# Scheduling an attention loop in blocks of two units, with a second root of 128x2048

**Trace summary.** The page is one execution under the profiler, slowest core; times in us unless marked ns, Lnnn a source line. Parts: engine busy times, 40 slices in busy tenths (PEclk is TensorE's granted clock), DMA queues, the critical chain, the costliest instruction groups (busy, mean ns, idle before and its releaser), DMA issues.

```text
span 2262.1 us, 28590 instructions; the slowest of 8 cores (2252.2 to 2262.1 us)
## 1 busy us (share of the span) xinstructions
PE 1807.8 (80%) x6976; PEld 613.9 (27%) x6976; DVE 1682.6 (74%) x1703; ACT 2061.1 (91%) x2270; POOL 2003.8 (89%) x1094
## 2 busy tenths in 40 slices
PE   4867878788777877788777777787777879998798
PEld 2412222222222222222222222222222222222244
DVE  8757777777777787777777787777777777776565
ACT  3679999999999999999999999999999999999611
POOL 0169999999999999999999999999999999999830
PEclk9979997999999998999899998999899995555799
DMA  6420101010010101010000001010100007000211
GB/s 178 140 48 1 24 1 25 1 24 1 1 25 1 24 1 25 1 24 1 15 10 10 15 1 24 1 24 1 24 1 15 2 1 191 1 0 1 93 71 80
DMA packets 16013, 63.63 MB, mean 28 GB/s; under 512 B 2800, under 2 KB 3184, under 8 KB 14576
## 3 DMA queue, kind: packets, MB, share of 16 engines
q1 hardware_dynamic: 13408, 51.33, 7.9%
q0 software_dynamic: 2448, 10.49, 2.8%
HBM read 50.93 MB, written 8.39 MB: 26 GB/s over the span
## 4 chain that ended last, share of the span: by engine, by line
ACT 47%; issue 33%; PE 13%; DVE 5%; ACTq 1%; POOL 1%; DMA 1%; SPq 0%; DVEq 0%; POOLq 0%
ACT yr L657 23%; ACT yr L668 22%; PE pp L275 3%; PE pS L424 3%; PE pp L447 2%; DVE yr L525 2%; PE pS L333 2%; PE pA L402 1%; ACT sE L678 1%; POOL wr L737 1%; ACTq L652 1%; ACT sq L663 1%; DVE bns L509 1%; PE pS L295 0%; PE pA L285 0%
## 5 line engine op out<-in xcount | busy, mean ns | idle before, releaser
L737 POOL TENSOR_TENSOR wr<-yr 128x1024 bf16<-128x1024 f32 x1024 | 1904.9, 1890 | 60.2 <-ACT yr L668 56.1
L525 DVE SCALAR_TENSOR_TENSOR yr<-yr,pS 128x1024 f32<-128x1024 f32 x1024 | 1249.8, 1221 | 494.7 <-ACT yr L657 486.4
L668 ACT ACTIVATE yr<-yr 128x1024 f32<-128x1024 f32 x1024 | 1112.0, 1086 | 1.0 <-DVE yr L525 1.0
L657 ACT ACTIVATE yr<-pS 128x1024 f32<-128x1024 f32 x1024 | 1072.3, 1047 | 28.7 <-PE pS L333 26.2
L333 PE MATMUL pS<-Qh,Kh 68*128 68x512 bf16 x2048 | 694.7, 424 | 403.1 <-DVE yr L525 385.9
L402 PE MATMUL pA<-wr,Vs 128*128 128x512 bf16 x2048 | 699.2, 427 | 2.2 <-POOL wr L737 2.2
L333 PEld LDWEIGHTS pS<-Qh,Kh 68*128 68x128 bf16 x2048 | 145.5, 99 | 922.7 <-issue 900.1
L402 PEld LDWEIGHTS pA<-wr,Vs 128*128 128x128 bf16 x2048 | 208.4, 106 | 342.8 <-issue 176.3
L275 PE MATMUL pp<-XnT,Wkq 128*128 128x512 bf16 x768 | 236.0, 397 | 2.7 <-ACT XnT L641 2.5
L275 PE MATMUL pp<-XnT,Wvg 128*128 128x512 bf16 x768 | 218.6, 392 | 0.8 <-ACT Vs L626 0.8
L275 PEld LDWEIGHTS pp<-XnT,Wkq 128*128 128x128 bf16 x768 | 76.9, 101 | 101.1 <-issue 19.7
(11 more groups left out here) (55 smaller groups left out, 679.6 us busy)
## 6 DMA issues: line engine op xcount, KB each, us to landing
xst<-x SPq DMA_DIRECT2D x32, 512.0 KB, 4.4
Kh<-st SPq DMA_DIRECT2D x16, 512.0 KB
xt<-x SPq DMA_DIRECT2D x16, 512.0 KB, 13.8
y<-xt SPq DMA_DIRECT2D x16, 512.0 KB, 2.7
Wkq<-w_kq POOLq DMA_DIRECT2D x8, 512.0 KB, 5.2
Wvg<-w_vg POOLq DMA_DIRECT2D x8, 512.0 KB, 5.2
Qh<-st SPq DMA_DIRECT2D x16, 256.0 KB
wffn<-w_ffn SPq DMA_DIRECT2D x1, 4096.0 KB, 23.9
```

Source lines behind the costliest of these rows:

```text
L525: vector.scalar_tensor_tensor(out=yr[:, o:o + 1024], in0=yr[:, o:o + 1024], scalar=0.5 / EPS, in1=pS[u % 2][:], op0=ALU.add, op1=ALU.mult) ...
L657: scalar.activation(out=yr[:, o:o + 1024], in_=pS[u % 2][:], func=AF.Abs_reciprocal_sqrt).then_inc(s_p1, 1)
L668: scalar.activation(out=yr[:, o:o + 1024], in_=yr[:, o:o + 1024], func=AF.Abs_reciprocal_sqrt, bias=EPS * EPS, scale=2.0 * EPS).then_inc(s ...
L737: gpsimd.tensor_tensor(out=wr[u % (2 * YB)][:], in0=yr[:, o:o + 1024], in1=yr[:, o:o + 1024], op=ALU.mult).then_inc(s_sq, 1)
```

**Timings so far.**

- Time, median of 3 runs: 2264.36 us (2261.16 to 2264.57)
- Time of the profiled execution: 2263.88 us
- Its span on the slowest core: 2262.1 us (cores: 2252.2 to 2262.1 us)
- ScalarE (ACT) busy: 2061.1 us, 91% of the span
- GpSimd (POOL) busy: 2003.8 us, 89%
- TensorE (PE) busy: 1807.8 us, 80%
- VectorE (DVE) busy: 1682.6 us, 74%
- 240 us from 870 us on: PE, DVE, ACT, POOL busy: 189.25, 183.78, 237.75, 235.48 us
- Granted TensorE clock, 150 to 1830 us: 0.91 to 0.97
- Granted TensorE clock, 1950 to 2070 us: 0.50

**Task.**

```python
P = X @ W_in + b_in                      # X is the layer norm of x; 16 heads, each with Q, K, V, G of 64
d2 = q2[..., :, None] + k2[..., None, :] - 2.0 * qk
W = (EPS + sqrt(max(d2, 0)))**-2         # EPS = 1e-4
W = W / (EPS + sum(W, axis=-1))
H = G * einsum('hbts,hbse->hbte', W, V)
x = x + H @ W_out + b_out
x = x + einsum('bsi,oi->bso', layernorm(x), sign(weight))
```

**Modification.** All engine programs now run over 512 blocks of two units. ScalarE does the two first roots of a block and then the second root of the block before, as one instruction over 128x2048. VectorE does the two products of a block, and its other work behind them. TensorE places the parts of a projection and the weighted sums between and behind the two scores, four blocks behind. GpSimd does its key squares and transfers between the two squares of a block or behind them, and squares two of the six key parts of a pair of heads in place of three; ScalarE squares four. The tables that say at which unit spliced work is done are written anew for blocks. The waits of `weighted_v` stand in a function of their own, and on VectorE the placing of V comes ahead of the evacuations.

```diff
--- before.py
+++ after.py
@@ -21,14 +21,16 @@
 EPS = 1e-4
 LNEPS = 1e-5
 NU = HEADS * 64
+NB = NU // 2
+BPP = 64
 UPP = 128
 NACC = HEADS * 4
 GPP = 24
 YB = 5
-LAG = 7
+LAGB = 4
 SQD = 2
-B0 = 3
-DRAIN = 48
+B0 = 1
+DRAIN = 24
 VROW = NT * 192
 
 
@@ -207,16 +209,18 @@
             return "G", gi - 12
         return "V", gi - 16
 
-    FIRST = [4 * i for i in range(12)] + [51, 58, 64, 70] + [76, 85, 88, 95, 98, 106, 109, 116]
-    EVAC = [4 * i + 4 for i in range(12)] + [55, 61, 67, 73] + [79, 88, 91, 98, 101, 109, 112, 119]
-    TURN = [82, 91, 94, 101, 104, 112, 115, 122]
-    PLACE = [83, 92, 95, 103, 105, 113, 116, 123]
-    HILO = [81, 82]
+    FIRST = [2 * i for i in range(12)] + [25, 28, 31, 34] + [37, 42, 44, 47, 49, 52, 55, 57]
+    EVAC = [f + 1 for f in FIRST]
+    TURN = [40, 45, 47, 50, 52, 55, 58, 60]
+    PLACE = [40, 45, 47, 50, 53, 55, 58, 61]
+    HILO = [41, 42]
+    SUMS = [24, 25, 27, 28, 30, 31, 33, 34, 36, 37, 39, 40]
+    KSQ = {22: 0, 25: 1, 28: 2, 31: 3, 34: 4, 37: 5}
 
     def bank_of(gi):
         if gi < 12:
             return gi % 2
-        return 1 if gi < 16 else (gi + 1) % 2
+        return 1 if gi in (12, 13, 14, 15, 16, 17, 19, 21, 23) else 0
 
     START = {FIRST[gi]: gi for gi in range(GPP)}
 
...
@@ -363,17 +367,18 @@
             if part == parts - 1:
                 i.then_inc(s_pp, 1)
 
+        def projection(q, j, part):
+            if j in FIRST:
+                gi = FIRST.index(j)
+                if part == 0:
+                    group_start(q, gi)
+                group_part(gi, part, 4)
+            elif j - 1 in FIRST:
+                group_part(FIRST.index(j - 1), 2 + part, 4)
+
         def splice(q, j):
-            for back in range(4):
-                gi = START.get(j - back)
-                if gi is not None:
-                    parts = 4 if gi < 12 else 3
-                    if back == 0:
-                        group_start(q, gi)
-                    if back < parts:
-                        group_part(gi, back, parts)
-            if 48 <= j < 84 and j % 6 < 2:
-                m = 2 * ((j - 48) // 6) + j % 6
+            if j in SUMS:
+                m = SUMS.index(j)
                 if m == 0:
                     tensor.wait_ge(s_ppf, GPP * (q - 1) + 11)
                 tensor.wait_ge(s_ksq, 12 + 6 * (q - 1) + m // 2 + 1)
...
@@ -396,21 +401,40 @@
             if u == 0:
                 tensor.wait_ge(s_hl, 2)
                 tensor.wait_ge(s_ms, 6)
+
+        def weighted_v(u, halves):
+            h, qc, g = unit(u)
+            hp, n = h % 2, u // 16
+            if 0 in halves:
+                weighted_waits(u)
             v = Vs[(h // 2) % 2]
-            for k in range(2):
+            for k in halves:
                 s = 2 * g + k
                 i = tensor.matmul(pA[n % 2][:], v[:, s * 192 + 64 * hp:s * 192 + 64 * hp + 128],
                                   wr[u % (2 * YB)][:, k * 512:(k + 1) * 512],
                                   start=(s == 0), stop=(s == NT - 1))
-            i.then_inc(s_av, 1)
-
-        for u in range(NU + LAG):
-            if u < NU:
-                scores(u)
-                if u // UPP + 1 < NPAIR:
-                    splice(u // UPP + 1, u % UPP - B0)
-            if u >= LAG:
-                weighted_v(u - LAG)
+            if 1 in halves:
+                i.then_inc(s_av, 1)
+
+        for b in range(NB + LAGB):
+            q, j = b // BPP + 1, b % BPP - B0
+            extra = b < NB - BPP
+            late = 2 * (b - LAGB)
+            if b < NB:
+                scores(2 * b)
+            if extra:
+                projection(q, j, 0)
+            if late >= 0:
+                weighted_v(late, (0,))
+            if b < NB:
+                scores(2 * b + 1)
+            if late >= 0:
+                weighted_v(late, (1,))
+            if extra:
+                projection(q, j, 1)
+                splice(q, j)
+            if late >= 0:
+                weighted_v(late + 1, (0, 1))
 
         def out_proj(t):
             if t == 0:
...
@@ -558,14 +582,15 @@
                 vector.wait_ge(s_e0, GPP) if h < 2 else vector.wait_ge(s_ppf, GPP * (h // 2))
                 vector.tensor_tensor(out=gated, in0=acc, in1=gated, op=ALU.mult).then_inc(s_h, 1)
 
-        for u in range(NU + DRAIN):
-            if u < NU:
-                second(u)
-            if u < NU - UPP:
-                splice(u // UPP + 1, u % UPP - B0)
-            k = u - 18 - LAG
-            if k >= 0 and k % 16 in (0, 4, 8) and k // 16 < NACC:
-                normalise(k // 16, (k % 16) // 4)
+        for b in range(NB + DRAIN):
+            if b < NB:
+                second(2 * b)
+                second(2 * b + 1)
+            if b < NB - BPP:
+                splice(b // BPP + 1, b % BPP - B0)
+            k = b - 9 - LAGB
+            if k >= 0 and k % 8 in (0, 2, 4) and k // 8 < NACC:
+                normalise(k // 8, (k % 8) // 2)
 
         def stats(t):
             vector.wait_ge(s_o, t + 1)
@@ -662,10 +687,10 @@
             scalar.wait_ge(s_ksum, 12 * q + 2 * i)
             scalar.activation(out=sq[:], in_=st[:, i * 1024:(i + 1) * 1024], func=AF.Square).then_inc(s_ksq, 1)
 
-        def third(u):
-            scalar.wait_ge(s_p2, u + 1)
-            o = (u % (2 * YB)) * 1024
-            scalar.activation(out=yr[:, o:o + 1024], in_=yr[:, o:o + 1024], func=AF.Abs_reciprocal_sqrt,
+        def third(b):
+            scalar.wait_ge(s_p2, 2 * b + 2)
+            o = (b % YB) * 2048
+            scalar.activation(out=yr[:, o:o + 2048], in_=yr[:, o:o + 2048], func=AF.Abs_reciprocal_sqrt,
                               bias=EPS * EPS, scale=2.0 * EPS).then_inc(s_p3, 1)
 
         def row_inverse(n):
@@ -678,17 +703,19 @@
             scalar.activation(out=sE[a0:a0 + 64, :], in_=pA[n % 2][r0:r0 + 64, :], func=AF.Abs_reciprocal_sqrt,
                               bias=EPS).then_inc(s_se, 1)
 
-        for u in range(NU + DRAIN):
-            if u < NU:
-                first(u)
-            if 1 <= u <= NU:
-                third(u - 1)
-            if u < NU - UPP:
-                j = u % UPP - B0
-                if 44 <= j < 80 and (j - 44) % 12 == 6:
-                    k_square(u // UPP + 1, (j - 44) // 6)
-            if u >= 16 + LAG and (u - 16 - LAG) % 16 == 0 and (u - 16 - LAG) // 16 < NACC:
-                row_inverse((u - 16 - LAG) // 16)
+        for b in range(NB + DRAIN):
+            if b < NB:
+                first(2 * b)
+                first(2 * b + 1)
+            if 1 <= b <= NB:
+                third(b - 1)
+            if b < NB - BPP:
+                i = KSQ.get(b % BPP - B0)
+                if i is not None and i % 3 != 0:
+                    k_square(b // BPP + 1, i)
+            k = b - 7 - LAGB
+            if k >= 0 and k % 8 == 0 and k // 8 < NACC:
+                row_inverse(k // 8)
 
         scalar.wait_ge(s_wf, 16)
         scalar.wait_ge(s_av, NU)
@@ -732,23 +759,26 @@
                                  op=ALU.mult).then_inc(s_ksq, 1)
 
         def square(u):
-            gpsimd.wait_ge(s_p3, u + 1)
+            gpsimd.wait_ge(s_p3, u // 2 + 1)
             o = (u % (2 * YB)) * 1024
             gpsimd.tensor_tensor(out=wr[u % (2 * YB)][:], in0=yr[:, o:o + 1024], in1=yr[:, o:o + 1024],
                                  op=ALU.mult).then_inc(s_sq, 1)
 
-        for u in range(NU + DRAIN):
-            if SQD <= u < NU + SQD:
-                square(u - SQD)
-            if u < NU - UPP:
-                q, j = u // UPP + 1, u % UPP - B0
-                if 44 <= j < 80 and (j - 44) % 12 == 0:
-                    k_square(q, (j - 44) // 6)
-                if j == 53 and q + 1 < NPAIR:
+        for b in range(NB + DRAIN):
+            j = b % BPP - B0
+            if SQD <= b < NB + SQD:
+                square(2 * (b - SQD))
+            if b < NB - BPP:
+                q = b // BPP + 1
+                if KSQ.get(j) in (0, 3):
+                    k_square(q, KSQ[j])
+                if j == 27 and q + 1 < NPAIR:
                     gpsimd.wait_ge(s_ppf, GPP * (q - 1) + 12)
                     gpsimd.dma_start(out=Wkq[:], in_=wkq_h[q + 1]).then_inc(s_wkq, 16)
-            if UPP <= u < NU and u % UPP == 2:
-                q = u // UPP
+            if SQD <= b < NB + SQD:
+                square(2 * (b - SQD) + 1)
+            if BPP <= b < NB and b % BPP == 1:
+                q = b // BPP
                 gpsimd.wait_ge(s_ppf, GPP * q)
                 if q + 1 < NPAIR:
                     gpsimd.dma_start(out=Wvg[:], in_=wvg_h[q + 1]).then_inc(s_wvg, 16)
```

More of the change, by code:

```diff
@@ L352, in group_start @@
                 tensor.wait_ge(s_ppf, done + gi)
-            elif gi == 17:
+            elif gi == 18:
                 tensor.wait_ge(s_hl, 2 * q + 2)
             else:
-                tensor.wait_ge(s_v, 8 * (q - 1) + gi - 17)
+                tensor.wait_ge(s_v, 8 * (q - 1) + (1 if gi == 17 else gi - 17))
         def group_part(gi, part, parts):
```

(9 more changed lines are left out.)

**Predicted.** The attention loop bounds, with ScalarE and GpSimd nearly full. From about 2004 us, the loop becomes 1930 plus some 25 of gaps and about 3 of later start, saving about 48: 2215 us, 8 times in 10 between 2192 and 2252.

**Outcome.** The edit cost 0.95% of the run time.

The kernel became slightly slower: a median of 2287.86 us (four runs, 2278.44 to 2297.36) against 2263.86 us (four runs, one more than above), a ratio of 1.0095 with a 95% interval of 1.0049 to 1.0140. In some runs of all kernels here the cores of a die had a lower granted clock than in the others (0.81 against 0.89 in the profiled run after the change, where the part behind the loop took 156 to 160 us on two such cores and 133 us on core 4), so the shortest time is given beside each ratio, and the rows after the change are those of core 4, whose die was undisturbed. Core 4 took 2262.5 us; before the change it took 2252.2 us.

The account below looks back on a forecast made before the run.

Parts of the forecast that it names:

- its own terms, 2004 us of loop less 1958 us: Attention loop: about 2004 us before; after, 1930 us plus some 25 us of gaps and about 3 us of later start.
- the term for GpSimd's waiting: Attention loop: GpSimd idled 60 us, 56 waiting for the second root; most of the 56 us would go.
- The saving on ScalarE: Second roots in the loop: one 2048-element operation replacing two saves 0.2 to 0.3 us a block, 100 to 150 us overall.
- ScalarE falls below GpSimd, which then sets the pace: Attention loop: ScalarE's load drops under GpSimd's, so not all of the 100 to 150 us reaches the end.
- GpSimd's own terms: GpSimd in the loop: 1024 squares about 1896 us, key squares 26 after losing seven (13 us), weight transfers 8.
- the 3 us forecast: Loop start: GpSimd's first square waits for two units, so it starts about 3 us later.
- VectorE's other work: VectorE per 3.75 us block: two 1.22 us products and one small operation fit; two or three small ones sometimes overrun.
- The way to the other side: Score buffers: late products stall ScalarE in most blocks; 0.15 us more per block gives about 2340 us; slower overall 0.10.

**Why the prediction was wrong.**

The prediction was 2215 us, a gain of 48 us (its own terms, 2004 us of loop less 1958 us, give 46 us); measured was a loss of 24 us by the medians (2287.86 against 2263.86 us) and of 17 us by the shortest times. The main cause of the outcome is that TensorE's order in a block doesn't bring the scores when ScalarE's new order wants them. ScalarE takes two first roots 0.90 us apart and then one long second root; TensorE has two matmuls of a projection and one of a weighted sum between the two scores, and a larger pile behind them. So ScalarE waited 57 us for its inputs in the loop in place of 17 us, and these 40 us, with 14 us of overlap that the first roots lost where ScalarE then idled, took back what the wide second root had saved (55 us).

Three runs show it. Moving only the projection part from between the two scores to behind them brought 21 us (2257.29 us at the shortest against 2278.44 us). Moving only one more matmul between them cost 23 us (2304.03 against 2280.62 us). With ScalarE's old order under the new order of the other engines the odd units' wait of 37 us fell to 2 us, but the even units' grew from 16 to 50 us, and the kernel took 2320.23 us. TensorE doesn't do more matmuls than before: while K and Q are projected, four stood between any two scores then, and three and five by turns now. What changed is when each is wanted.

In the prediction's own sum the step that failed is the term for GpSimd's waiting: it was to lose most of its 56 us, with some 25 us of gaps remaining. It waited 77.5 us ahead of its squares (core 4), 20 us more than before (57.6 us). If the added waiting (40 us) and the added lost overlap (12 us, with 2 us less lost on second roots) were taken out of the loop, it would be about 1957 us, 39 us less than before. That is an estimate from the sums of the trace, and no run shows it.

**The saving on ScalarE was mis-sized.** The prediction took 0.2 to 0.3 us a block, 100 to 150 us in all, from the durations of operations over 512 and 1024 elements (0.36 to 0.40 us apart), less something for overlap. From start to start, two narrow second roots cost 2 x 0.967 us and a wide one 1.827 us: 0.107 us a block, 55 us in all. Making it narrow again within the new order cost ScalarE 47 us, and the kernel 31 us at the shortest. Of the 55 us, 8 went to the seven key squares; the 47 us that are left are less than half of the forecast's lower end. The error lay in reading durations where neighbours overlap: by durations the saving is 2 x 1.083 us less 1.936 us, 0.23 us a block, as forecast, but each of the two narrow roots shares its end with the start of the next operation. The spacing of starts was in the timeline before. The Trainium skill, "ScalarE: Activation LUTs", section "What ACT_TABLE_LOAD costs", states 186 ns and 0.833 ns an element for an operation whose scale and bias are immediate, as the kernel gives them for the second root, and an overlap of about 93 ns with the next; by these figures of the Trainium skill, as an estimate, a wide root saves 93 ns. This case's trace agrees: where the next operation followed at once, the median from start to start was 0.947 us for a narrow second root and 1.800 us for a wide one, 94 ns less than two narrow ones.

**"ScalarE falls below GpSimd, which then sets the pace" failed.** ScalarE's own work was 1946 us after the change (945.8 + 935.3 + 37.3 + 27.7, lost overlap in it), GpSimd's about 1930 us (1024 squares at 1.85 us, 26.5 us of key squares and 7 us of starting transfers). Neither engine had a reserve to take up ScalarE's waits: GpSimd's waiting for the second root went from 53 to 74 us (core 4) in place of falling.

**GpSimd's own terms were right.** The squares cost the same, and seven fewer key squares gave 13 us (39.6 to 26.5 us). The start was a little later than the 3 us forecast: the first square began 8.4 us behind the first first root, against 3.7 us before; at the end of the loop the last square ended 5.9 us behind the last second root, against 2.4 us, which the prediction had not counted.

**VectorE's other work was no cause.** The prediction feared that small operations behind the two products would overrun the block. In the traces after the change (cores 4 to 7, all pairs of heads but the last) only some 2 of the 43 us in waits of over 0.15 us were for scores that started as soon as a product had freed their buffer, and none of these products stood behind a small operation. In the last pair of heads, where there are no projections, the odd units' first roots still waited 6 to 8 us on each core: their scores started about 0.25 us after the product had freed the buffer, because one matmul of a weighted sum stood ahead of them at half of the clock.

**The way to the other side was named, and given too little weight.** The prediction's strongest way to a loss was that with both first roots ahead of the second root, and projections between the scores, a late product would stall ScalarE in most blocks, at 0.15 us a block. The runs showed a stall of 0.08 us a block (40 us over 512), in about a third of the blocks (some 180 of 512), and not through a late product but through matmuls ahead of the scores. That part needed no run to be foreseen: in the order written in the diff, a projection part and half of a weighted sum lie between two scores that ScalarE wants 0.90 us apart, and at half the clock those alone take three times 0.43 us.

What stays open: with the projection behind both scores there were still 41 us of waiting, most of it ahead of even units behind weighted sums; an order that removes these too was not tried. Nor was VectorE's or GpSimd's order changed by itself, or ScalarE's new order run over TensorE's old one, so that what each order costs alone is not shown.

**What to carry to other kernels.**

When the engine with the most work is relieved, look for the engine that comes next and for what feeds the relieved one: 55 us of saved work were worth nothing here, because the engine then waited 40 us more and lost overlap with each wait. When one engine's order changes, write down when it now wants each input, and lay the feeding engine's order beside it, at the slowest clock that the trace shows: here moving two matmuls from ahead of a score to behind it gave 21 us, though other scores then came later. Size a merged instruction by the spacing of starts in the timeline, not by durations, and check that an experiment which reorders a loop is not merely a rotation of it. When a wait stays in total, look whether it is still the same wait.

**What the runs showed of the hardware.**

TensorE's granted clock made the late scores dear. In the pairs of heads with spliced work, cores 4 to 7 after the change spent 16% of the time at half of the clock, but 35 of the 48 us that ScalarE idled there ahead of first roots lay in that time; before the change it was 12% of the time and 9 of 14 us. A matmul of 512 columns then took 0.43 us from start to start against 0.22 us, so that two scores took 1.01 us in place of 0.60. The Trainium skill, "TensorE: Matmul & The Clock Gate", section "What's actually happening", says that the clock has two levels, 1.2 and 2.4 GHz, and that the throttled one is the default which activity releases. The granted clock of this case's stretches shows both levels, 0.5 and 1.0 of the full clock. An order that mostly fits at the full clock missed its deadlines at the other: after the change 12 of 376 odd units' first roots a core waited over 0.15 us at the full clock, and 31 of 72 at half of it.

The cost of a ScalarE operation depended on whether the next one followed at once. A first root then took 0.904 us from start to start (the median, on core 4), the same ahead of a second root as ahead of another first root; where ScalarE idled behind it, it took 1.025 us. So each wait cost some 0.12 us more than the idle time that the trace shows for it.
